# Attention denominators turned to one row for each head: strip products, one 128x128 reciprocal, spreading products

### Which function is being tuned?

```python
def _L0_xattn_ref(q, k, v, mask, Wq, bq, Wk, bk, Wv, bv, Wo, bo):
    ...
    scores = jnp.einsum('bhqd,bhkd->bhqk', qh, kh) / np.sqrt(D_K).astype(np.float32)
    scores = jnp.where(mask[:, None, :, :] == 0, jnp.float32(-1000000000.0), scores)
    probs = jax.nn.softmax(scores, axis=-1)
    ctx = jnp.einsum('bhqk,bhkd->bhqd', probs, vh)
    concat = ctx.transpose(0, 2, 1, 3).reshape(q.shape[0], -1, HIDDEN)
    return concat @ Wo.T + bo
...
x = x + jnp.tanh(g_xattn[0]) * _L0_xattn_ref(_layernorm(x, axis=-1), ctx_1024, ctx_1024, mask_BxSxS2_if1, L0_xattn_Wq, L0_xattn_bq, L0_xattn_Wk, L0_xattn_bk, L0_xattn_Wv, L0_xattn_bv, L0_xattn_Wo, L0_xattn_bo)
x = x + jnp.tanh(g_ffn[0]) * _L0_ffn_ref(_layernorm(x, axis=-1), L0_ffn_Wr, L0_ffn_br, L0_ffn_W1, L0_ffn_W2)
```

### What was edited?

For each block, eight products with a 128x32 matrix of zeros and ones (`pick`) bring the denominators to O1: partition 32t+u holds a head's 128 denominators of token strip t (every head stands twice). One reciprocal of 128x128 is taken. Eight products with `spread_w` copy each head's row to its 16 channels in S0 and S1. VectorE then multiplies both halves of the context from there, after `slots_and_q_lo` in place of before, and the projection starts when both are there. `cn` has two buffers. GpSimd builds the two constants once. The loop of the attention stage is gone: all twelve steps are written out, waits are on constants, and the increments that counted passed waits are gone.

```diff
-    step(Blk(0, 0), None, None, None, None)
...
-    with eng.Fori(0, B - 2) as i:
-        step(Blk(i + 2, 0), Blk(i + 1, 1), Blk(i + 1, 0), Blk(i, 1), Blk(i, 0))
-        step(Blk(i + 2, 1), Blk(i + 2, 0), Blk(i + 1, 1), Blk(i + 1, 0), Blk(i, 1))
...
+    blocks = [Blk(k) for k in range(NBLK)]
+    for k in range(NBLK + 4):
+        step(*(blocks[i] if 0 <= i < NBLK else None for i in (k, k - 1, k - 2, k - 3, k - 4)))
...
+                def sum_constants():
...
+                    done(pool.memset(pick[:], 0.0))
+                    done(pool.memset(spread_w[:], 1.0))
...
+                        done(pool.affine_select(out=z, in_=z, compare_op=ALU.not_equal, fill=1.0, base=0,
+                                                pattern=[[0, 2], [-DK, NH // 2]], channel_multiplier=1))
...
@@ ScalarE: sums(b, g)
-                    if g % 2 == 0:
-                        wait(act, s["ctx_done"], 2 * (b.k - 1) + g // 2 + 1)
+                    if g == 0:
+                        wait(act, s["den_turned"], b.k)
+                        wait(act, s["ctx_done"], HC * (b.k - 1))
...
@@ VectorE
-                def context(b, c):
-                    cch.begin(HC * b.k + c)
-                    dve.wait_ge(s["den_ready"], 8 * b.k + 4 * c + 4)
-                    wait(dve, s["ctx_done"], 2 * b.k + c)
-                    cch.link(dve.reciprocal(rden[:], den[:, c, :]))
+                def reciprocals(b):
+                    dve.wait_ge(s["den_turned"], b.k + 1)
+                    wait(dve, s["rc_spread"], b.k)
+                    dve.reciprocal(rc[:], O[1][:, P:2 * P]).then_inc(s["rc_ready"], 1)
+
+                def context(b):
+                    dve.wait_ge(s["den_ready"], 8 * (b.k + 1))
+                    dve.wait_ge(s["rc_spread"], b.k + 1)
                     wait(dve, s["wo_done"], T * b.k)
-                    dve.tensor_tensor(ctxn[:, c, :], cn[:, c, :], rden[:], ALU.mult).then_inc(s["ctx_done"], 1)
+                    for c in range(HC):
+                        dve.tensor_tensor(ctxn[:, c, :], cn[b.h][:, c, :], SC[c][:], ALU.mult).then_inc(s["ctx_done"], 1)
...
@@ VectorE: step, the usual branch
                     if c is not None:
-                        context(c, 1)
+                        reciprocals(c)
                     if a is not None or d is not None:
                         slots_and_q_lo(d, a)
                     if c is not None:
+                        context(c)
                         residual(c)
...
                         maxes(a, 3)
-                    if b is not None:
-                        context(b, 0)
...
@@ TensorE
+                def turn_sums(b):
+                    if b.k == 0:
+                        pe.wait_ge(s["sum_const"], SUM_CONST)
+                    pe.wait_ge(s["den_ready"], 8 * (b.k + 1))
+                    for c in range(HC):
+                        for t in range(T):
+                            mm = pe.matmul(O[1][STRIP * t:STRIP * (t + 1), P:2 * P], pick[:, c, :],
+                                           den[:, c, t * P:(t + 1) * P], start=(c == 0), stop=(c == HC - 1))
+                    mm.then_inc(s["den_turned"], 1)
+
+                def spread(b):
+                    pe.wait_ge(s["rc_ready"], b.k + 1)
+                    k = min(b.k + 2, NBLK)
                     pe.wait_ge(s["max_done"], HC * T * k)
                     pe.wait_ge(s["mx_ready"], k)
                     for c in range(HC):
-                        if c == 1:
-                            pe.wait_ge(s["ctx_done"], 2 * b.k + 2)
+                        for t in range(T):
+                            mm = pe.matmul(SC[c][:, t * P:(t + 1) * P], spread_w[:, c, t, :], rc[:], start=True, stop=True)
+                    mm.then_inc(s["rc_spread"], 1)
...
@@ TensorE: step
                     if a is not None:
                         queries(a)
+                    if c is not None:
+                        turn_sums(c)
                     if b is not None:
                         values(b, 0)
                     if d is not None and not (b is None and c is not None):
                         ranks(d)
+                    if c is not None:
+                        spread(c)
                     if b is not None:
                         key_scores(b, 2)
```

More of the change, by code:

```diff
@@ L39, with __init__, wait, run_blocks @@
 class Blk:
[L42 to L50, removed]
+    def __init__(self, k):
+        self.k, self.m, self.h = k, k // 2, k % 2
+def wait(eng, sem, value):
+    if value > 0:
         eng.wait_ge(sem, value)
-        if passed is not None and not isinstance(value, int):
-            eng.sem_inc(passed, 1)
-def run_blocks(eng, step):
-    step(Blk(0, 0), None, None, None, None)
-    step(Blk(0, 1), Blk(0, 0), None, None, None)
-    step(Blk(1, 0), Blk(0, 1), Blk(0, 0), None, None)
-    step(Blk(1, 1), Blk(1, 0), Blk(0, 1), Blk(0, 0), None)
-    with eng.Fori(0, B - 2) as i:
-        step(Blk(i + 2, 0), Blk(i + 1, 1), Blk(i + 1, 0), Blk(i, 1), Blk(i, 0))
-        step(Blk(i + 2, 1), Blk(i + 2, 0), Blk(i + 1, 1), Blk(i + 1, 0), Blk(i, 1))
[L67 to L70, removed]
+def run_blocks(step):
+    blocks = [Blk(k) for k in range(NBLK)]
+    for k in range(NBLK + 4):
+        step(*(blocks[i] if 0 <= i < NBLK else None for i in (k, k - 1, k - 2, k - 3, k - 4)))
 class Tile:
@@ L218, in build @@
         den = sb("den", [P, HC, BLK], f32, A)
-        rden = sb("rden", [P, BLK], f32, A)
-        cn = sb("cn", [P, HC, BLK], f32, A)
+        pick = sb("pick", [P, HC, STRIP], f32, A)
+        spread_w = sb("spread_w", [P, HC, T, P], f32, A)
+        rc = sb("rc", [P, P], f32, A)
+        cn = [sb(f"cn{i}", [P, HC, BLK], f32, A) for i in range(2)]
         ctxn = sb("ctxn", [P, HC, BLK], f32, A)
@@ L315, in load_x @@
                 def load_x(n):
-                    wait(sp, s["xn_ready"], T * (n.k - 1), s["sp_passed"])
+                    wait(sp, s["xn_ready"], T * (n.k - 1))
                     sp.dma_start(xt[n.h][:], x_v[n.k]).then_inc(x_in[n.h], 16)
                 def load_masks(n):
-                    wait(sp, s["tmask_ready"], n.k - 1, s["sp_passed"])
+                    wait(sp, s["tmask_ready"], n.k - 1)
                     sp.dma_start(mi[n.h][:], mask_v[n.k]).then_inc(m_in[n.h], 16)
-                    wait(sp, s["kmask_ready"], n.k - 1, s["sp_passed"])
+                    wait(sp, s["kmask_ready"], n.k - 1)
                     sp.dma_start(miT[n.h][:], maskT_v[n.m, n.h]).then_inc(m_in[n.h], 16)
                 def load_rows(b):
-                    if isinstance(b.k, int) and b.k < 2:
+                    if b.k < 2:
                         sp.wait_ge(s["setup_dve"], SETUP_DVE)
-                    wait(sp, scat[b.h], 16 + 16 * T * b.m, s["sp_passed"])
+                    wait(sp, scat[b.h], 16 + 16 * T * b.m)
                     sp.dma_start(pay[b.h][:, :, 0:H], x_v[b.k]).then_inc(rows_in[b.h], 16)
                 def step(n, a, b, c, d):
-                    if n is not None and not (isinstance(n.k, int) and n.k == 0):
+                    if n is not None and n.k > 0:
                         load(n)
@@ L343, in _ @@
                 const("keys_in", bk_c[:], bk)
-                load_x(Blk(0, 0))
+                load_x(Blk(0))
                 weights("wq_in", wq[:], WqT)
@@ L348, in _ @@
                 const("wv_in", bv_b, bv.partition_broadcast(P))
-                load_masks(Blk(0, 0))
+                load_masks(Blk(0))
                 weights("wo_in", wo_t, WoT)
@@ L355, in _ @@
                 const("router_in", br_b[:], br.rearrange("e o -> o e").partition_broadcast(P))
-                run_blocks(sp, step)
+                run_blocks(step)
                 sp.wait_ge(s["tab_ready"], 1)
-                load_weights(sp, 0, Blk(0, 0))
+                load_weights(sp, 0, Tile(0))
             @blk.gpsimd
@@ L421, in token_masks @@
                 def token_masks(a):
-                    wait(pool, m_in[a.h], 32 * (a.m + 1), s["pool_passed"])
-                    wait(pool, s["tok_scored"], 2 * T * (a.k - 1), s["pool_passed"])
+                    wait(pool, m_in[a.h], 32 * (a.m + 1))
+                    wait(pool, s["tok_scored"], 2 * T * (a.k - 1))
                     pool.tensor_scalar(mb[a.h][:], mi[a.h][:], 0.0, -BIG, ALU.is_equal, ALU.mult)\
@@ L432, in bias_rows @@
                 def bias_rows(b):
-                    if isinstance(b.k, int) and b.k == 0:
+                    if b.k == 0:
                         pool.wait_ge(s["setup_dve"], SETUP_DVE)
-                    wait(pool, rows_in[b.h], 16 * (b.m + 1), s["pool_passed"])
+                    wait(pool, rows_in[b.h], 16 * (b.m + 1))
                     pool.tensor_tensor(pay[b.h][:, :, 0:H], pay[b.h][:, :, 0:H],
@@ L440, in rstd @@
                 def rstd(b, moments, eps_out, result, ready, done_, steps):
-                    wait(pool, ready, T * (b.k + 1), s["pool_passed"])
+                    wait(pool, ready, T * (b.k + 1))
```

(113 more changed lines are left out.)

21 lines of the change are left out of this document (10 added, 11 removed).

### Where does the old version spend its time?

How to read it: one execution, slowest core, us unless ns; L and a number is a source line. 1 busy time by engine, 2 the same in 40 slices (tenths; PEclk the granted TensorE clock), 3 DMA queues, 4 the chain that set the end, 5 groups by cost and what they waited for, 6 DMA issues and landing times.

```text
span 547.1 us, 9692 instructions
## 1 busy us (share of the span) xinstructions
PE 485.5 (89%) x3314; PEld 370.0 (68%) x3314; DVE 395.0 (72%) x704; ACT 329.1 (60%) x503; POOL 185.6 (34%) x193
## 2 busy tenths in 40 slices
PE   4789999999999998885059999999999999999993
PEld 3343454445454454353058999999999999999993
DVE  3753958798889878676657677876877778777861
ACT  1546666566756554341067687776767777687760
POOL 6950242445443535134401322322132232322311
PEclk9889999999999999586559999999999999999998
DMA  6732011030301011111296677667757775676400
GB/s 172 228 115 77 20 42 55 27 111 21 115 36 51 19 60 39 40 39 48 96 338 224 220 277 234 224 207 251 254 189 230 255 252 193 209 271 232 139 21 19
DMA packets 56330, 77.25 MB, mean 141 GB/s; under 512 B 9162, under 2 KB 47179, under 8 KB 56288
## 3 DMA queue, kind: packets, MB, share of 16 engines
q1 hardware_dynamic: 52272, 65.51, 37.0%
q0 software_dynamic: 4016, 11.20, 5.8%
HBM read 65.50 MB, written 11.77 MB: 141 GB/s over the span
## 4 chain that ended last, share of the span: by engine, by line
PE 42%; DMA 2%; DVE 2%; ACT 2%; issue 1%; SPq 1%; POOL 0%; POOLq 0%
PE O L1426 19%; PE S L1413 15%; PE T L1413 8%; DMA g<-bins 2%; DVE h_l L1351 1%; PE X L1399 1%; ACT h_h L1311 1%; ACT h_f L1307 1%; DVE w_l L1333 0%; POOL out L1276 0%; DVE xe L1346 0%; SPq L1250 0%; SPq L297 0%; SPq L298 0%; DVE o L1365 0%
## 5 line engine op out<-in xcount | busy, mean ns | idle before, releaser
L1276 POOL DMA_INDIRECT out<-o,o_idx x39 | 65.1, 1670 | 208.9 <-DVE o L1365 166.3
L1426 PE MATMUL O<-w_h,h_h 128*128 128x256 f32 x312 | 91.7, 294 | 1.0 <-DVE h_l L1351 0.5
L1426 PE MATMUL O<-w_h,h_l 128*128 128x256 f32 x312 | 88.2, 283 | 0.0
L1426 PE MATMUL O<-w_l,h_h 128*128 128x256 f32 x312 | 88.1, 283 | 0.0
L1413 PE MATMUL S<-xeT_h,w_h 128*128 128x256 f32 (+1 forms) x240 | 67.8, 283 | 2.1 <-DVE xeT_l L1356 2.1
L1413 PE MATMUL S<-xeT_l,w_h 128*128 128x256 f32 (+1 forms) x240 | 68.1, 284 | 0.0
L1413 PE MATMUL S<-xeT_h,w_l 128*128 128x256 f32 (+1 forms) x240 | 68.0, 283 | 0.0
L1351 DVE TENSOR_TENSOR h_l<-h_f,h_h 128x512 fp32r<-128x512 f32 x78 | 51.9, 688 | 20.9 <-ACT h_h L1311 20.9
L1338 DVE TENSOR_TENSOR w_l<-w_raw,w_h 128x2048 fp32r<-128x2048 f32 x23 | 52.7, 2289 | 14.2 <-ACT w_h L1298 14.2
L1426 PEld LDWEIGHTS O<-w_h,h_h 128*128 128x128 f32 x312 | 59.5, 191 | 3.4 <-DVE h_l L1351 2.7
L1426 PEld LDWEIGHTS O<-w_l,h_h 128*128 128x128 f32 x312 | 59.7, 191 | 0.0
(11 more groups left out here) (184 smaller groups left out, 1112.6 us busy)
## 6 DMA issues: line engine op xcount, KB each, us to landing
w_raw<-W SPq DMA_DIRECT2D x46, 1024.0 KB, 6.7
g<-bins SPq DMA_DIRECT2D x16, 260.0 KB, 3.0
xt<-x SPq DMA_DIRECT2D x8, 512.0 KB, 4.6
pay<-x SPq DMA_DIRECT2D x8, 512.0 KB, 3.5
bins<-padding POOLq DMA_DIRECT2D x2, 1170.0 KB, 7.7
mi<-mask SPq DMA_DIRECT2D x8, 128.0 KB, 4.5
miT<-maskT SPq DMA_DIRECT2D x8, 128.0 KB, 2.7
g<-bins SPq DMA_DIRECT2D x7, 130.0 KB, 2.1
```

What stands on the lines that cost most here:

```text
L1276: pool.indirect_dma_start(out=out_rows, out_offset=bass.IndirectOffsetOnAxis(ap=o_idx[b.h][:, t:t + 1], axis=0), in_=o_sb[b.h][:, t, :], i ...
L1426: mm = pe.matmul(O[t][:, 0:H], hh[b.h][:, f, z], ww[b.h][:, f, :], start=(f == 0 and n == 0), stop=(f == FC - 1 and n == 2))
```

### What were the times without the change?

| what | value |
|---|---|
| TensorE products busy | 485.5 us, 89% of the span |
| VectorE busy | 395.0 us, 72% |
| ScalarE busy | 329.1 us, 60% |
| GpSimd busy | 185.6 us, 34% |
| reciprocal 128x512, L767 | 16 times, 3344 ns each, from 56.7 us to 243.7 us |
| reciprocal 128x32, L812 | 350 ns |
| product with it 128x512, L769 | 16 times, median 693 ns |
| turned maxima, L1037, two successive starts in the written-out steps | 82.26 us and 109.84 us |
| experts' stage | from about 272 us |

### What happened to the run time?

New time over old: 1.0384, so slower.

The changed kernel takes 569.96 us (median, 565.47 to 570.89) against 548.45 us: a ratio of 1.0384, 95% interval 1.0324 to 1.0443. The profiled execution took 569.44 us, its span is 567.7 us (547.1 before). It is slower by 21.5 us, inside the predicted range; but the sum came out through terms that missed on both sides.

A forecast was written before the change was run, and what follows sets the result against it. The prediction took TensorE to bound the attention stage. Six full-clock blocks gave 13 us, the seventh 5.6 and the last about 4: 22.6 us slower, taken down to 19 for TensorE's pauses, hence 568 us, range 557 to 577.

The forecast's parts named there:

- TensorE sets the pace: Attention stage: TensorE is the bound, busy 20.21 us of 21 between 171 and 192 us, against 18.35 for VectorE.
- The price of the products: TensorE's added work per block: turned sums 0.64 us and spreading 2.2 us, together 2.85 us.
- 0.7 us a block comes back from VectorE: Where projection or residual waited for the normalized context: maybe 0.7 us a block returns, of 5.7 us that VectorE wins.
- The unrolling gives nothing: Attention loop: a block written out ahead of it takes no less (27.6 us against 26.1), so unrolling itself should give nothing.
- The end of the stage: Last two blocks at low clock: additions near double, 5.6 us for the seventh and about 4 for the last.
- Faster through residual and maxima: Rival: reciprocals delay TensorE there; freed VectorE shortens blocks and keeps the clock up, giving 543 us; chance of faster 0.11.

### Why the forecast held in sum and missed in its terms

The forecast was 568 us, the measured time 569.96 us against 548.45 before. The main cause of the loss is that the change moved work from an engine that had time to the one that sets the pace. In the written-out kernel without the change TensorE is busy 25.12 us of a block of 25.83 us at the full granted clock of 2.4 GHz. The new products alone, computed but not used, made the blocks 28.05 us and the kernel 554.1 us, 10.2 us above the 543.9 us of the same kernel without them (12.0 us in the traces of the attention stage). Using them cost about as much again, 11.0 us (9.9 in the traces), by the handoffs that come with them, and building their constants early 4.9 us (3.5 in the traces).

**TensorE sets the pace: right.** Issuing the spreading products a second time, where nothing waits for them, made each steady block 1.8 us longer, which is the time they hold the engine. Taking the reciprocals' 5 us a block from VectorE in the written-out kernel changed its time by nothing that can be measured (545.2 us against 543.9 us, with intervals of the two ratios that overlap) and its blocks by 0.1 us on average.

**The price of the products: direction right, size over.** The forecast was 2.85 us a block, 0.64 for the turned sums and 2.2 for the spreading. They hold TensorE 0.46 and 1.77 us, 2.2 us together, and 2.1 us is what the steady blocks grew by in the kernel with the products alone (28.05 against 25.95 us, means of four). Both terms were sized by the durations of rows, and the rows of the new products are near them (0.65 and 2.02 us); but the next product starts 0.2 us before such a row ends, and what a group costs runs from its start to the start of the next.

**0.7 us a block comes back from VectorE: wrong.** In the written-out kernel taking all of the reciprocals away gave back 0.1 us a block. Hardly a wait of the trace stood behind the 0.7 us: from 108 to 216 us of the kernel before, TensorE waited once for the normalized context, for 0.3 us. In its place stands a cost that the forecast lacked: TensorE waits 0.4 us a block for the short reciprocal, and in two of the six steps 0.7 us for both halves of the context, where the old kernel could project the first half while VectorE worked at the second. From block 2 on the blocks are 28.6 us, and 29.2 in those two, against 28.05 with the products alone.

**The unrolling gives nothing: wrong.** It gives 4.7 us, 0.9%: with the loop alone written out the kernel took 543.9 us (ratio 0.9909, 0.9882 to 0.9937). The forecast, and the table of times before, took the 27.6 us interval from 82.26 to 109.84 us for a written-out step. It is the first step inside the loop: block 0's maxima are turned at 32.67 us, so the interval that ends at 82.26 us, 25.44 us long, is the last written-out one. The first halves of both iterations took 1.5 and 1.3 us more than the same steps written out, the second halves 0.3 us. What of the loop costs this is not shown: writing it out also took away its waits on register values and the increments that counted them (9206 instructions in the profile in place of 9692). By the Trainium skill, Runtime: NRT & Kernel Launch, section Instruction fetch mechanics, a taken branch to code outside the window held ahead makes the engine fetch it before it goes on. The 1.3 us at the second iteration stand where such a branch is taken; the 1.5 us at the first stand where the loop is only entered, so that can be a part of the cause at most, and no run here shows the fetch itself.

**The start of the stage: left out.** GpSimd builds the constants in 3.9 us ahead of the first token masks, and TensorE's first token scores need those. The forecast doesn't name the constants, and so puts them at nothing. In the trace the first turned maxima come 3.4 us late; with the constants one step later they stand where they stood before the change, and the kernel took 565.1 us, 4.9 us less.

**The end of the stage: direction right, size over.** The forecast had 9.6 us for the last two blocks. At a low granted clock (0.53 from 234 to 248 us) the rows of the seventh block's sums and spreading took 1.08 and 3.76 us, 4.8 of the 5.6 us that were forecast. But from block 7's maxima to the table the change added 3.7 us, and the products alone 0.7 us over the same kernel without them, at a higher granted clock (0.75 against 0.71). How much of them went into TensorE's pauses there and how much the clock gave back isn't separated. Where the products are used, the chain of the last block shows: TensorE is idle 1.06 us ahead of the spreading and 1.43 us ahead of the projection.

**Faster through residual and maxima: it didn't come.** Taking the reciprocals away in the kernel with its loop gave 2.8 us (545.8 us, ratio 0.9947). In the traces the two steps that begin an iteration of the loop gained 2.1 us and the other intervals lost 0.5; and the change removes the loop anyway.

So the nearness of the sum is luck in good part. In a steady block the forecast was 2.15 us net. Measured are 2.0 for the products, 0.7 for the handoffs and 0.4 less for the loop, each as a mean over six intervals: 2.3 us, or 14.0 us against 13. The start added 3.4 us that were not in the sum, and the end 3.7 us in place of 9.6. The forecast's terms added up to 22.6 us, of which it took 3.6 off for TensorE's pauses; the traces have 21.1 us up to the end of the attention stage.

How much of the 11.0 us for using the products is the handoffs' own stays open by a few us. The traces give them 4.5 us in the six intervals and 4.2 us in the end of the stage, and 1.2 us at the start, where stretches of low clock lie differently from kernel to kernel.

### What carries over to other kernels?

Before work is moved to TensorE, ask what it waits for in that stage: at 25.1 us busy of 25.8 every product costs its own time, and one reciprocal of 0.96 us in place of two of 3.34 us on an engine with slack bought next to nothing. Price a group of products from its start to the start of the next. Count a handoff to another engine and back as a cost of its own. Split a change in two when half of it helps: the loop written out alone took 543.9 us. And place one-time constants of GpSimd behind the first work that others wait for.

### What did the runs show of the hardware?

A loop of two iterations on five engines, with its waits on register values, cost 3.4 us in its four steps against the same steps written out, most of it (1.5 and 1.3 us) in the first step of each iteration.

More work on TensorE came with a higher granted clock elsewhere. With 1.8 us more in each of six blocks the kernel lost 5.8 us only, and its mean granted clock was 0.948 to 0.957 in four runs against 0.938 to 0.949. Part of that isn't the added work's doing: between 36 and 46 us the granted clock was 0.72 on average in the changed kernel, and the eight query products took 6.05 us; with the products doubled it was 1.00 there and they took 3.70 us, although no product had been added yet at that point. The stage had started 0.9 us later; whether that moved the clock isn't shown. So times that rest on stretches of low clock move by some 3 us for reasons outside the code compared, and blocks at full clock are the safer measure.

A product of VectorE with two operands in SBUF took 1.35 to 1.68 us in place of 0.69 in the five places where GpSimd added the bias rows meanwhile. Kernel before, timeline:

```profile
173.81 2.37 POOL L436 TENSOR_TENSOR pay<-pay,bo_b 128x1024 f32<-128x1024 f32 x1
...
175.06 1.68 DVE L769 TENSOR_TENSOR ctxn<-cn,rden 128x512 f32<-128x512 f32 x1
```

The changed kernel in its last block:

```profile
267.78 1.28 DVE L786 TENSOR_TENSOR ctxn<-cn,S 128x512 f32<-128x512 f32 x2 [3.93 <-PE S L1118]
268.01 2.35 POOL L423 TENSOR_TENSOR pay<-pay,bo_b 128x1024 f32<-128x1024 f32 x1 [5.18 <-DMA pay<-x]
...
269.20 1.20 DVE L823 TENSOR_TENSOR z<-z,br_b 128x32 f32<-128x32 f32 x1
```

The Trainium skill, GPSIMD Engine Reference, section 1. Specifications, says that GpSimd shares its SBUF interfaces with VectorE, in contention with instructions that read two SBUF inputs. The trace agrees: 1.68 us with GpSimd at work, 0.69 us without. The new form, with one operand in PSUM, kept its time there: 1.28 us for two, as in the blocks where it runs alone, while the small product L823 with both operands in SBUF took 1.20 us in place of 0.19. That gain, too, lay on VectorE and was worth next to nothing here.
